# Channel mixing in float16 pairs from step 4 on, with a table of block rows in DRAM and four sets of x buffers

**Profiler page.** How to read it: one execution, slowest core, us unless ns; L and a number is a source line. 1 busy time by engine, 2 the same in 40 slices (tenths; PEclk the granted TensorE clock), 3 DMA queues, 4 the chain that set the end, 5 groups by cost and what they waited for, 6 DMA issues and landing times.

```text
span 170.8 us, 3685 instructions
## 1 busy us (share of the span) xinstructions
PE 163.1 (96%) x965; PEld 103.9 (61%) x965; DVE 113.3 (66%) x301; ACT 105.4 (62%) x322; POOL 99.7 (58%) x175
## 2 busy tenths in 40 slices
PE   6999999999999999999999999999999999999970
PEld 2788887555575655556565656557565556656520
DVE  6788799774748566574848657474847657474844
ACT  4785997648564673848465573857466484856261
POOL 3543708848393865839394764829385683838032
PEclk9999999999999999999999999999999999999998
DMA  5864121432414133532415133341414243240113
GB/s 167 283 197 114 65 71 63 127 129 71 186 40 152 61 131 123 124 130 67 151 50 174 64 130 123 91 162 61 131 61 143 111 127 127 61 181 14 61 63 123
DMA packets 12001, 19.26 MB, mean 113 GB/s; under 512 B 1785, under 2 KB 3162, under 8 KB 11994
## 3 DMA queue, kind: packets, MB, share of 16 engines
q1 hardware_dynamic: 9930, 17.50, 30.4%
q10 hardware_dynamic: 1104, 1.18, 2.2%
q0 software_dynamic: 960, 0.49, 1.2%
HBM read 10.78 MB, written 8.39 MB: 112 GB/s over the span
## 4 chain that ended last, share of the span: by engine, by line
PE 84%; issue 6%; DVE 5%; POOL 1%; ACT 1%; POOLq 1%; DVEq 0%
PE h_ps L847 18%; PE z_ps L937 14%; PE z_ps L941 14%; PE z_ps L939 14%; PE u_ps L964 3%; PE u_ps L965 3%; PE u_ps L966 3%; PE m_ps L979 3%; PE m_ps L977 3%; PE m_ps L978 3%; PE z_ps L869 1%; DVE ht_lo L567 1%; POOLq L52 1%; POOL resid L397 1%; PE z_ps L895 1%
## 5 line engine op out<-in xcount | busy, mean ns | idle before, releaser
L397 POOL TENSOR_TENSOR resid<-z_sb,x_sb 128x512 f32<-128x512 f32 x32 | 40.7, 1288 | 12.4 <-DVE z_sb L749 7.8
L937 PE MATMUL z_ps<-w_hi,ht_hi 128*128 128x512 f16 (+1 forms) x124 | 47.2, 381 | 0.0
L939 PE MATMUL z_ps<-w_lo,ht_hi 128*128 128x512 f16 (+1 forms) x124 | 47.2, 380 | 0.0
L941 PE MATMUL z_ps<-w_hi,ht_lo 128*128 128x512 f16 (+1 forms) x124 | 47.2, 380 | 0.0
L564 DVE TENSOR_TENSOR ht_lo<-h_ps,ht_hi 128x512 f16<-128x512 f32 x28 | 19.4, 692 | 31.1 <-ACT ht_hi L435 31.1
L847 PEld LDWEIGHTS h_ps<-mix,x_sb 128*128 128x128 f32 x256 | 33.4, 198 | 8.1 <-POOL mix L374 4.3
L847 PE MATMUL h_ps<-mix,x_sb 128*128 128x128 f32 x256 | 36.4, 288 | 0.5 <-POOL mix L374 0.4
L435 ACT CAST ht_hi<-h_ps 128x512 f16<-128x512 f32 (+1 forms) x32 | 18.5, 577 | 22.8 <-PE h_ps L847 22.8
L493 ACT ACTIVATE z_squares<-z_sb 128x512 f32<-128x512 f32 x32 | 20.2, 631 | 19.1 <-DVE z_sb L749 18.2
L355 POOL DMA_INDIRECT mix_row<-in_cond_w,index_now x28 | 27.6, 986 | 6.3 <-issue 4.9
L485 ACT ACTIVATE x_squares<-x_sb 128x512 f32<-128x512 f32 x28 | 17.6, 630 | 12.6 <-DMA x_sb<-in_x 12.4
(11 more groups left out here) (125 smaller groups left out, 210.8 us busy)
## 6 DMA issues: line engine op xcount, KB each, us to landing
x_sb<-in_x SPq DMA_DIRECT2D x32, 256.0 KB, 2.9
out<-out_sb SPq DMA_DIRECT2D x31, 256.0 KB, 2.0
w_raw<-in_w_t ACTq DMA_DIRECT2D x3, 256.0 KB, 3.3
mix_row<-in_cond_w,index_now POOLq DMA_INDIRECT x28, 2.7
a_raw<-in_a_t ACTq DMA_DIRECT2D x1, 256.0 KB, 6.5
w_raw<-in_w_t SPq DMA_DIRECT2D x1, 256.0 KB, 5.8
bias_all<-in_bias SPq DMA_DIRECT2D x1, 256.0 KB, 4.2
b_raw<-in_b_lora SPq DMA_DIRECT2D x1, 256.0 KB, 4.4
```

The costliest lines, as they stand in the source:

```text
L397: nc.gpsimd.tensor_tensor(resid[j][:, :], z_sb[j][:, :], x_sb[par][j][:, :], ALU.add)\
L937: nc.tensor.matmul(z_ps[j][:, :], h_hi[:, k, rows_j], wt_hi[:, k, :], start=(k == 0), stop=False)
L939: nc.tensor.matmul(z_ps[j][:, :], h_hi[:, k, rows_j], wt_lo[:, k, :], start=False, stop=False)
L941: last = nc.tensor.matmul(z_ps[j][:, :], h_lo[:, k, rows_j], wt_hi[:, k, :], start=False, stop=(k == K - 1))
```

**Starting point.**

- time, median of 3 runs: 173.47 us (172.97 to 174.59)
- profiled execution, own time / span: 172.59 us / 170.8 us
- TensorE (PE) busy: 163.1 us, 96% of the span, clock granted 0.996
- VectorE (DVE) busy: 113.3 us, 66%
- ScalarE (ACT) busy: 105.4 us, 62%
- GpSimd (POOL) busy: 99.7 us, 58%
- mixing (L847, float32, 128x128), its share of the chain that ended last: 18%
- load of an x tile, 256 KB, issue to landing: 2.9 us

**Reference program.**

```python
def cond(x, condition, weights):           # x (128, 32, 512), condition (128,), weights (16, 32, 32)
    return jnp.einsum('bct,bcd->bdt', x, weights[condition])

def ffn(h, W, b, A, B, p_scores):          # W (512, 512), A (8, 512, 16), B (8, 16, 512)
    z = jnp.einsum('bsd,od->bso', h, W) + b
    u = jnp.einsum('bsd,edr->ebsr', h, A)
    m = jnp.einsum('ebsr,ero,e->bso', u, B, p_scores)
    norm_z = jnp.linalg.norm(z, axis=-1, keepdims=True)
    norm_m = jnp.linalg.norm(m, axis=-1, keepdims=True)
    gamma = jnp.minimum(0.5 * norm_z / (norm_m + 1e-6), 1.0)
    return z + gamma * m

out = x + ffn(cond(x, itok, weights), W, b, A, B, p_scores)
```

**Modification.** From step 4 on the mixing is three float16 products, high by high, high by low and low by high, for each of the four chunks of a tile. The scale now goes to x: ScalarE writes the scaled high half in float16, VectorE the low half. The table is scaled and split once, in step 2, and written as block rows (1 MB with the zeros) to DRAM; from there each tile's block matrix is gathered, high and low, so that GpSimd scales and spreads no rows from step 4 on. x has four sets of buffers instead of two, resid has two sets, the four square roots of a step are one instruction, and the outputs of a step are formed by VectorE in the next step. The diff, cut to its core (`quads` calls `step` for four steps at a time where `pairs` did for two):

```diff
+FIRST_MIX16 = 4
+X_SETS = 4
...
+        x16_hi = slots(sb, "x16_hi", TILES, [P, feat], F16)
+        x16_lo = slots(sb, "x16_lo", TILES, [P, feat], F16)
+        mix16 = [slots(sb, f"mix16_{par}_", TILES, [P, 2, nbatch, chan], F16) for par in range(2)]
+        eps16_base = sb("eps16_base", [P, 1])
+        r_rows = sb("r_rows", [P, TILES], I32)
+        block_size = per_row * 2 * P + chan
+        spread = sb("spread", [P, nbatch * block_size // 2])
+        spread16 = spread[:, :].bitcast(F16)
+        spread_own = spread16.rearrange("p (n f) -> p n f", f=block_size)[:, :, 0:per_row * 2 * P]\
+            .rearrange("p n (i h m) -> p n i h m", i=per_row, h=2)
+        table16 = nc.dram_tensor("mix16_table", (nbatch * mix_rows.shape[0], 2 * P), F16).ap()
+        spread_off = sb("spread_off", [P, 1], I32)
+        mix_index16 = sb("mix_index16", [P, tiles], I32)
...
-        x_sb = [slots(sb, f"x_sb{par}_", TILES, [P, feat]) for par in range(2)]
+        x_sb = [slots(sb, f"x_sb{q}_", TILES, [P, feat]) for q in range(X_SETS)]
...
-        resid = slots(sb, "resid", TILES, [P, O])
+        resid = [slots(sb, f"resid{par}_", TILES, [P, O]) for par in range(2)]
...
+                        if later(s):
+                            sp.wait_ge(resid_done[j], s - 1)
+                        load_x(s + 2, (q + 2) % X_SETS, j)
...
+                if isinstance(s, int) and s == FIRST_MIX16 - 2:
+                    sp.wait_ge(spread_hi_done, 1)
+                    sp.wait_ge(spread_lo_done, nbatch)
+                    for n in range(nbatch):
+                        at = slice(n * mix_rows.shape[0], (n + 1) * mix_rows.shape[0])
+                        sp.dma_start(table16[at, :].rearrange("(p i) d -> p (i d)", i=per_row),
+                                     spread16[:, n * per_row * 2 * P:(n + 1) * per_row * 2 * P])\
+                            .then_inc(table16_in, 16)
...
+            def gather16(par, j, index):
+                nc.gpsimd.indirect_dma_start(
+                    out=mix16[par][j][:, :, :, :].rearrange("p h n c -> p (h n c)"), out_offset=None, in_=table16,
+                    in_offset=bass.IndirectOffsetOnAxis(ap=index, axis=0),
+                ).then_inc(mix16_in[par][j], 16)
...
+                if has_after_next and mix_half(s):
+                    for j in range(TILES):
+                        pool.wait_ge(mix16_in[par][j], 16 * (2 * quad + q // 2 - 1))
                 if has_next and in_half(s + 1):
                     cast_sums(s)
                 for j in range(TILES):
-                    if has_next:
-                        spread_next(s, pair, par, j)
+                    if has_next and not mix_half(s + 1):
+                        spread_next(s, par, j)
                     if has_after_next:
-                        take_index(s + 2, j)
+                        take_index(s + 2, par, j)
                 residual(0)
                 if has_after_next:
                     for j in range(TILES):
-                        pool.wait_ge(mix_done[j], s + 1)
+                        if mix_half(s + 2):
+                            pool.wait_ge(h_done[j], s + 1)
+                        else:
+                            pool.wait_ge(mix_done[j], s + 1)
                         pool.wait_ge(index_done[j], s + 1)
                 residual(1)
...
+                    if isinstance(s, int) and s == FIRST_MIX16 - 2:
+                        pool.wait_ge(table16_in, 16 * nbatch)
                     for j in range(TILES):
-                        gather(par, j, index_now[j][:, 0:1])
-            pairs(pool, step)
+                        if mix_half(s + 2):
+                            gather16(par, j, index_now[par][j][:, 0:1])
+                        else:
+                            gather(par, j, index_now[par][j][:, 0:1])
+                if isinstance(s, int) and s < 2:
+                    half = nbatch * block_size // 4
+                    nc.gpsimd.memset(spread[:, s * half:(s + 1) * half], 0.0).then_inc(spread_zeroed, 1)
...
+                if mix_half(s):
+                    nc.scalar.activation(to[:, :, j * P:(j + 1) * P], h_ps[j][:, :, :], ACT.Copy, scale=2.0 ** -16)\
+                        .then_inc(ht_hi_done[j], 1)
+                else:
+                    nc.scalar.copy(to[:, :, j * P:(j + 1) * P], h_ps[j][:, :, :]).then_inc(ht_hi_done[j], 1)
...
+            def split_lines16():
+                act.wait_ge(spread_zeroed, 2)
+                nc.scalar.activation(spread_own[:, :, :, 0, 0:chan],
+                                     lines[:, :, :].unsqueeze(1).to_broadcast([P, nbatch, per_row, chan]),
+                                     ACT.Copy, scale=up_all[:, 1:2].bitcast(F32)).then_inc(spread_hi_done, 1)
...
+                def split_x(j):
+                    act.wait_ge(r_now_done, s)
+                    act.wait_ge(h_done[j], s + 1)
+                    nc.scalar.activation(x16_hi[j][:, :], x_sb[next_q][j][:, :], ACT.Copy,
+                                         scale=r_now[1 - par][:, j:j + 1].bitcast(F32)).then_inc(x16_hi_done[j], 1)
...
+                def all_roots():
+                    for j in range(TILES):
+                        act.wait_ge(z_squared[j], s + 1)
+                        act.wait_ge(m_squared[j], s + 1)
+                    wait_freed(act, gam_open_done, s)
+                    nc.scalar.activation(root[:, :, :], sumsq[:, :, :], ACT.Sqrt).then_inc(root_done, 1)
...
+                if isinstance(s, int) and s == FIRST_MIX16 - 2:
+                    split_lines16()
                 square_z(0)
+                if has_next and mix_half(s + 1):
+                    split_x(0)
                 if has_next:
                     split_u()
-                norm_z(0)
+                if has_next and mix_half(s + 1):
+                    split_x(1)
+                if not has_next:
+                    act.wait_ge(z_squared[0], s + 1)
+                    act.wait_ge(gam_open_done, s)
+                    roots(0, slice(0, 1))
                 if isinstance(s, int) and s == 0:
                     split_b()
                 if isinstance(s, int) and s == 1:
                     split_w16(K - 1)
                 if has_next:
                     split_ht(0, s + 1)
+                    square_m(0)
+                    split_ht(1, s + 1)
                     square_z(1)
-                    norm_z(1)
-                    square_m(0)
-                    norm_m(0)
-                    split_ht(1, s + 1)
                     square_m(1)
-                    norm_m(1)
...
+                if mix_half(s):
+                    nc.vector.scalar_tensor_tensor(out=ht16_lo[:, :, at], in0=h_ps[j][:, :, :], scalar=2.0 ** -16,
+                                                   in1=ht16_hi[:, :, at], op0=ALU.mult, op1=ALU.subtract)\
+                        .then_inc(ht_lo_done[j], 1)
...
+                if not mix_half(s + 1):
+                    nc.vector.tensor_scalar(r_rows[:, :], k_now[:, :], r_base[:, 0:1], -1.0,
+                                            ALU.subtract, ALU.mult).then_inc(r_rows_done, 1)
+                nc.vector.tensor_scalar(r_now[1 - par][:, :], k_now[:, :], float(200 * ONE_BIT), -1.0,
...
+            def split_lines16():
+                dve.wait_ge(spread_hi_done, 1)
+                for n in range(nbatch):
+                    nc.vector.scalar_tensor_tensor(out=spread_own[:, n, :, 1, 0:chan], in0=lines[:, :, :],
+                                                   scalar=up_all[:, 1:2].bitcast(F32),
+                                                   in1=spread_own[:, n, :, 0, 0:chan],
+                                                   op0=ALU.mult, op1=ALU.subtract).then_inc(spread_lo_done, 1)
+            def step(s, quad, q, has_next, has_after_next):
+                par = q % 2
+                next_q, next_in = next_set(quad, q)
+                def split_x(j):
+                    dve.wait_ge(x16_hi_done[j], s - (FIRST_MIX16 - 2))
+                    nc.vector.scalar_tensor_tensor(out=x16_lo[j][:, :], in0=x_sb[next_q][j][:, :],
+                                                   scalar=r_now[1 - par][:, j:j + 1].bitcast(F32),
+                                                   in1=x16_hi[j][:, :], op0=ALU.mult, op1=ALU.subtract)\
+                        .then_inc(x16_lo_done[j], 1)
...
+                every = slice(0, TILES)
+                def output(t, j):
+                    dve.wait_ge(gam_done, t + 1)
+                    dve.wait_ge(resid_done[j], t + 1)
+                    wait_freed(dve, stored[j], 16 * t)
                     nc.vector.scalar_tensor_tensor(out=out_sb[j][:, :], in0=m_ps[j][:, :],
-                                                   scalar=gam[j][:, 2:3], in1=resid[j][:, :],
+                                                   scalar=gam[:, j:j + 1],
+                                                   in1=resid[par if t is s else 1 - par][j][:, :],
```

(129 more changed lines are left out.)

160 lines of the change are left out of this document (86 added, 74 removed).

**Predicted.** TensorE, busy 9.68 us of each 9.68 us step from step 2 on, was taken to set the time. 173.5 - 7.0 (mixing) + 0.7 (VectorE) + 1.7 (table) = 168.9 us, range 166.6 to 172.5.

**Outcome.** Change in run time: +1.4%.

The changed kernel takes 175.68 us (175.47 to 176.69, 4 runs) beside 173.44 us (172.97 to 174.59, 4 runs): ratio 1.0139, 95% interval 1.0081 to 1.0196. In a later comparison it took 174.00 us (12 runs) beside 172.64 us, ratio 1.0053 (1.0016 to 1.0089). Ratios are taken over fast runs alone, those within 1.5% of the kernel's fastest, and medians over all; in the later comparison that leaves out four of the changed kernel's twelve runs (175.7 to 176.8 us) and one of the other's 17. The changed kernel is slower by about half a per cent to one and a half; the forecast was 168.9 us.

What follows compares the result with a forecast made beforehand.

Steps and rivals of the forecast that it cites:

- The float16 mixing costs 1.30 us a step where the float32 one cost 1.88: TensorE's mixing, each step: twelve float16 multiplications a tile at 0.054 us, weight loads hidden; saves 0.58 us a step.
- VectorE just fits, at 0.06 us a step: VectorE between z products: about ten operations in series, some 6.2 us against 6.5; allowance 0.06 us a step, 0.7 us.
- Twelve steps win: Steps 4 to 15: each saves 0.58 us of TensorE time through the float16 mixing, 7.0 us together.
- The table costs 1.7 us: Step 2's 1 MB table write takes perhaps 5 us; GpSimd waits, step 3's bound comes late, a 1.7 us stall.
- Nothing else changes: Rest of the kernel: no term in the sum; TensorE's queue length counts as long as nothing new starves it.

**Why the prediction was wrong.**

The main cause: the float16 mixing wins 4.61 us in steps 4 to 14, and the change gives all of it back around them: 2.67 us in step 3, where TensorE waits for a table that lands in DRAM too late, 1.48 in the tail (from the last chunk of z in step 15 to the end) and 1.01 in steps 1 and 2. With the table made one step earlier, its buffer zeroed at the start, and the last gamma in its old form, the kernel takes 168.45 us, 2.3% less than before, and step 3 takes 9.24 us in place of 12.36 or 13.22.

- **The float16 mixing costs 1.30 us a step where the float32 one cost 1.88.** Right: 0.66 and 0.67 us, 0.055 us for a multiplication of 128 columns, weight loads hidden.
- **VectorE just fits, at 0.06 us a step.** Right for the ordinary step: 9.24 us against 9.73 on average, 0.49 us won where 0.52 was forecast. It is wrong where a pass of four steps begins: steps 4, 8 and 12 take 9.45, 9.67 and 9.33 us, 0.21, 0.43 and 0.09 more than the others, 0.7 us together. In them r_now, the scale by which x is split, takes 0.61, 0.83 and 0.49 us, in the others about 0.40, which is the same 0.21, 0.43 and 0.09 more; in each step from 3 on it ends with GpSimd's addition of x to z, and TensorE waits for the split (0.36 us in step 8). Why that addition falls later in these steps was not tried.
- **Twelve steps win.** Eleven do: the first float16 mixing, for step 4, stands in step 3, whose gain vanishes in its stall.
- **The table costs 1.7 us.** The mechanism was right, the size was not: step 3 became 2.67 us longer. The 5 us allowed for the four writes were about right (5.31 us from the first issue to the first gather), but TensorE waited 2.43 us for the bound instead of 1.7, and another 0.47 for the split of x that hangs on it. With the sums cast ahead of the wait for the table they came in time, and TensorE waited 2.3 us for the gather instead; there the table and the gather landed later than in the first trace of the change, and why is open. With GpSimd's order as it was and the table a step earlier the stall is gone, so it is the landing that sets step 3. In some runs the idle time also halves TensorE's clock (0.52 for 3.2 us), which makes step 3 13.22 us.
- **Nothing else changes.** This is the step that failed: the sum has no term for the rearranged outputs, roots and buffers or for the zeroing of the table's buffer, and gives no reason. The tail grew by 1.48 us, steps 1 and 2 by 1.01 us. With the float32 mixing kept and all the rest of the change in place the tail and steps 1 and 2 are as long (7.88, 11.73 and 10.29 us), so the loss comes with that rest. In the tail the new gamma multiplies two tensors and stood still for 1.12 us beside GpSimd's addition; in its old form it took 0.26 us and the tail 6.68. In step 2 it is the zeroing of the table's buffer: moved to the start, step 2 takes 9.60 us for 10.35. In step 1 two splits of the weights took 2.42 us beside GpSimd's addition, 1.40 before, and the change puts another split, of b (0.83 us), ahead of them on VectorE; TensorE then waits 1.22 us at the end of the step. Which of the two makes the 0.72 us was not tried.

The sum: forecast -6.3 (steps) + 1.7 (table) = -4.6 us. The traces from step 1 to the end give -4.61 + 2.67 + 1.01 + 1.48 = +0.55 us, a ratio of 1.003. Of the 5.15 us between the two, 2.49 lie in what the forecast put at nothing, 1.69 in the steps and 0.97 in the table. The repetition measured 1.0053 (1.0016 to 1.0089). The first comparison gave 1.0139; in its trace another 2.35 us lie before step 1, where TensorE waits 1.11 us for the first x tile and its first multiplications then take longer (four of z 1.85 us for 1.01). The late start does not always come with the change: the changed kernel reached step 1 at 21.87 and at 18.74 us, the kernel before at 19.52 in its one trace. The kernel before, too, took 174.2 to 174.8 us in six of 42 later runs at mean clocks of 0.993 or more, without a trace that shows why; whether the late start comes more often with the change is not shown. Only one of the first four runs left a trace, so for the other three this stays open too.

**What to carry to other kernels.**

Price a change of a steady step also in its first use: what the new step reads must have landed before it, with the whole series (split, write, gather, landing) counted back from the engine that sets the time, not from the first engine that waits. When a kernel is rearranged, read the prologue and the tail again operation by operation; there the chain is bare, and a small operation that stands still for a microsecond costs all of it. Cutting two traces at the same instruction of each step shows in one table where a gain went, and separates it from a start that varies from run to run.

**What the runs showed of the hardware.**

- A VectorE operation on one or two columns can stand still until a GpSimd operation ends: r_now (the scale of x, 128x2, from SBUF to SBUF) took 0.16 us alone and up to 0.95 beside GpSimd's addition of two SBUF tensors, the product of two 128x1 tensors 0.15 and 1.12. Not so k_now, the operation before r_now, which reads PSUM (at most 0.16 beside the same addition), and gamma on one column with its other operands as scalars (0.26 and 0.27). The Trainium skill, SBUF — State Buffer, section "SBUF: two separate sides", says that VectorE and GpSimd share a pair of ports as an exclusive lock, which a VectorE operation needs for its whole length if it is in a two-port mode, or if it has two SBUF inputs and the GpSimd operation reads SBUF; these durations agree, while which mode r_now ran in is not seen in a trace.
- TensorE's granted clock fell from 1.00 to 0.50 (2.4 to 1.2 GHz) with idle gaps of 2.25 and 2.6 us, and stayed there for about 3 us of work; with gaps of 2.43 and 2.34 us in other runs it stayed at 1.00. So the same stall made step 3 of the same kernel 12.36 us long in one run and 13.22 in another. The Trainium skill, TensorE: Matmul & The Clock Gate, section "What's actually happening", knows the clock in just these two levels, set by recent activity; the rows agree.
- The time at which TensorE reaches step 1 varied between 18.74 and 21.87 us over eight traces with nearly the same first loads, so totals of a few runs do not tell such kernels apart at the level of one per cent.
